# Second product of T on 66 columns, split parameter loads, a joint last group and a new order

**Profiler page.** One profiled execution on the slowest core, in us unless ns is written; L12 is line 12 of the kernel. 1 busy time (PEld: TensorE's weight loads), 2 busy tenths in 40 slices (PEclk: granted clock), 3 DMA queues, 4 the chain that ended last, 5 costly groups with the idle time before them and its releaser, 6 DMA issues.

```text
span 128.8 us, 3669 instructions
## 1 busy us (share of the span) xinstructions
PE 120.6 (94%) x1072; PEld 118.0 (92%) x1072; DVE 96.7 (75%) x393; ACT 100.5 (78%) x437; POOL 72.2 (56%) x130
## 2 busy tenths in 40 slices
PE   6979799999999999999999999999999999999940
PEld 6857799999999999999999999999999999989940
DVE  1687599999987897979867767867877769875640
ACT  3388679997989999989887889878786979884440
POOL 7465565876993689169669554454433434562250
PEclk9999999999999999999999999999999999999995
DMA  0337333300000010100010001010101010110112
GB/s 28 94 100 217 112 110 99 101 25 5 3 0 8 0 41 3 41 5 20 20 46 3 20 20 25 20 43 0 33 15 39 7 34 8 41 43 21 45 28 74
DMA packets 10242, 5.14 MB, mean 40 GB/s; under 512 B 880, under 2 KB 10224, under 8 KB 10224
## 3 DMA queue, kind: packets, MB, share of 16 engines
q1 hardware_dynamic: 10088, 4.85, 13.6%
q10 hardware_dynamic: 136, 0.07, 0.2%
HBM read 2.82 MB, written 2.10 MB: 38 GB/s over the span
## 4 chain that ended last, share of the span: by engine, by line
PE 83%; SPq 7%; DMA 3%; DVE 1%; ACT 1%; issue 1%; POOLq 0%; POOL 0%
PE ps_down L1316 16%; PE ps_ffn L1303 9%; PE ps_ffn L1305 8%; PE ps_y L1285 6%; PE ps_y L1273 6%; PE ps_chain L1281 6%; PE ps_pq L1371 5%; PE ps_tgn L1333 5%; SPq L274 5%; PE ps_tgn L1340 4%; PE ps_pq L1349 4%; PE ps_pq L1356 3%; DMA down_i<-L_ffn_w_down_dram 3%; PE ps_ffn L1385 3%; PE ps_pq L1363 3%; PE ps_tgn L1327 2%
## 5 line engine op out<-in xcount | busy, mean ns | idle before, releaser
L324 POOL TENSOR_TENSOR rstd<-meansq,neg_half 128x2 f32<-128x2 f32 (+1 forms) x51 | 34.7, 684 | 36.8 <-ACT squares L456 36.5
L1316 PE MATMUL ps_down<-downT,h 128*128 128x128 f32 x180 | 24.2, 277 | 0.0
L1316 PEld LDWEIGHTS ps_down<-downT,h 128*128 128x128 f32 x180 | 21.9, 192 | 0.2 <-DVE X L941 0.2
L461 ACT ACTIVATE silu<-ps_ffn 128x256 f32<-128x256 f32 (+1 forms) x48 | 18.1, 379 | 4.7 <-PE ps_ffn L1305 3.5
L853 DVE SCALAR_TENSOR_TENSOR h<-ps_ffn,silu 128x256 f32<-128x256 f32 (+1 forms) x48 | 19.2, 408 | 3.3 <-ACT silu L461 3.0
L1303 PE MATMUL ps_ffn<-x3hi,gateT 128*128 128x256 f32 (+1 forms) x48 | 16.7, 349 | 0.4 <-DVE h L853 0.4
L330 POOL TENSOR_TENSOR rstd<-var,neg_half 128x2 f32<-128x2 f32 (+1 forms) x17 | 12.2, 716 | 5.7 <-DVE var L870 5.6
L847 DVE SCALAR_TENSOR_TENSOR UT<-ps_chain,neg_c,UT 128x128 f32<-128x128 f32 x31 | 10.7, 345 | 5.4 <-PE ps_chain L1281 5.1
L340 POOL TENSOR_SCALAR xs<-xn 128x256 f32<-128x256 f32 (+1 forms) x17 | 13.8, 819 | 1.2 <-ACT xn L482 1.1
L1303 PE MATMUL ps_ffn<-x3hi,upT 128*128 128x256 f32 (+1 forms) x48 | 13.5, 282 | 0.0
L1305 PE MATMUL ps_ffn<-x3lo,upT 128*128 128x256 f32 (+1 forms) x48 | 13.5, 281 | 0.0
(11 more groups left out here) (154 smaller groups left out, 349.8 us busy)
## 6 DMA issues: line engine op xcount, KB each, us to landing
out_dram<-X SPq DMA_DIRECT2D x32, 64.0 KB
X<-L_attn_x_dram SPq DMA_DIRECT2D x31, 64.0 KB
gate_i<-L_ffn_w_gate_dram SPq DMA_DIRECT2D x1, 192.0 KB, 2.8
up_i<-L_ffn_w_up_dram SPq DMA_DIRECT2D x1, 192.0 KB, 3.0
down_i<-L_ffn_w_down_dram SPq DMA_DIRECT2D x1, 192.0 KB, 3.8
X<-L_attn_x_dram ACTq DMA_DIRECT2D x1, 64.0 KB
w_rows<-L_attn_W_dram SPq DMA_DIRECT2D x1, 64.0 KB, 2.3
w_rows<-L_attn_Wkv_dram SPq DMA_DIRECT2D x1, 64.0 KB, 2.1
```

The lines of the kernel that those rows point to most:

```text
L324: g.tensor_tensor(rstd[i][:, cols], meansq[i][:, cols], neg_half[:, js], ALU.pow).then_inc(rstd_done[i], 1)
L461: s.activation(silu[ffn_buffer(c)][t][:, chunks(j), :], tile_bank(c, t, j)[:, chunks(j), :], ACT.Silu, scale=QSCALE * SQRT_D).then_inc(sil ...
L1316: last = mm(down_rows(c, j), h[ffn_buffer(c)][t][:, j, :], downT[:, t, :], start=(t == 0), stop=(t == HT - 1))
```

**Starting point.**

- median of 3 runs: 130.24 us (129.88 to 130.25)
- profiled execution, its span: 130.51 us, 128.8 us
- TensorE (PE) busy: 120.6 us (94%)
- ScalarE (ACT) busy: 100.5 us (78%)
- VectorE (DVE) busy: 96.7 us (75%)
- GpSimd (POOL) busy: 72.2 us (56%)
- mean granted TensorE clock: 0.989 of full speed

**Reference program.**

```python
v = einsum('bsd,ed->bse', xn, Wkv[d:]) + bkv[d:]      # xn = layernorm(x)
def step(W, inp):                                     # over the 256 steps
    xt, vt = inp
    y = xt @ W.T
    gW = 2/(b*d) * ((y - vt).T @ xt)
    return W - eta * gW, y
x = x + layernorm(ys)
h = silu(layernorm(x) @ wg.T) * (layernorm(x) @ wu.T)  # int32 weights / 127, hidden 384
x = x + layernorm(h @ wd.T)
```

**Patch.** The second product of T computes 66 rows instead of 96 and writes columns 64 to 127 of its bank; the third then writes columns 0 to 63. The four attention parameters are loaded by ScalarE's queue instead of SyncE's, eta with a semaphore of its own; each FFN matrix has its own semaphore. The two masks are stored once and broadcast. The last group's gate, up, silu and product run for both chunks at once, in other banks. The stores of chunks 29 and 31 are issued by ScalarE. One warming matmul is left out. The lists of calls of all engines are reordered (cut here to the start and end of TensorE's, and parts of ScalarE's).

```diff
-            sp.dma_start(eta_col[:], eta.partition_broadcast(P)).then_inc(attn_params_loaded, 16)
-            sp.dma_start(w_rows[0][:], w0).then_inc(attn_params_loaded, 16)
-            sp.dma_start(w_rows[1][:], wkv[D:2 * D, :]).then_inc(attn_params_loaded, 16)
-            sp.dma_start(b_col[:], bkv[0, D:2 * D].rearrange("(p o) -> p o", o=1)).then_inc(attn_params_loaded, 16)
...
+            def store_last(n):
+                act.wait_ge(out_done, n + 1)
+                act.dma_start(out_rows[:, :, n, :], X[:, n, 0:D]).then_inc(last_stored, 16)
...
+            act.dma_start(eta_col[:], eta.partition_broadcast(P)).then_inc(eta_loaded, 16)
+            act.dma_start(w_rows[0][:], w0).then_inc(attn_params_loaded, 16)
+            act.dma_start(w_rows[1][:], wkv[D:2 * D, :]).then_inc(attn_params_loaded, 16)
+            act.dma_start(b_col[:], bkv[0, D:2 * D].rearrange("(p o) -> p o", o=1)).then_inc(attn_params_loaded, 16)
             act.wait_ge(consts, 6)
             s.activation(table_probe[:], neg_half[:], ACT.Silu)
+            scale_masks()
+            evict_xt(0)
             sum_weights()
-            evict_xt(0)
-            scale_masks()
             evict_xt(1)
...
-            def ffn_weights(i):
-                dve.wait_ge(ffn_params_loaded, 3 * 16)
+            def cast_weights(i):
+                dve.wait_ge((gate_loaded, up_loaded, down_loaded)[i], 16)
...
             def t_second(u):
                 pe.wait_ge(p_added, u + 1)
                 for j in pairs(u):
-                    last = mm(pq(u)[0:NSQ_COLS, j, 0:HALF], Nsq[u % SLOTS][:, j, :], TT[u][:, j, HALF:P],
+                    last = mm(pq(u)[0:QQ_COLS, j, HALF:P], Nsq[u % SLOTS][:, j, 0:QQ_COLS], TT[u][:, j, HALF:P],
                               start=True, stop=True)
...
             keep_warm(10)
             x_transposed(0)
-            keep_warm(1)
             x_transposed(1)
             gram(0)
             gram(1)
             setup(0)
             n_squared(0)
             setup(1)
+            n_squared(1)
+            x_transposed(2)
             t_first(0)
-            n_squared(1)
+            t_first(1)
+            gram(2)
             t_second(0)
-            x_transposed(2)
-            t_first(1)
+            t_second(1)
+            x_transposed(3)
+            ffn_weights(0)
...
+            down(13, 0)
+            xn3_transposed(15, 0)
+            down(13, 1)
             gate_up(14, 0)
+            xn3_transposed(15, 1)
             gate_up(14, 1)
-            xn3_transposed(15, 0)
             gate_up(14, 2)
-            down(13, 0)
-            down(13, 1)
-            gate_up(15, 0, 0)
-            xn3_transposed(15, 1)
-            gate_up(15, 1, 0)
-            gate_up(15, 2, 0)
-            gate_up(15, 0, 1)
-            gate_up(15, 1, 1)
+            gate_up(15, 0)
+            gate_up(15, 1)
+            gate_up(15, 2)
             down(14, 0)
             down(14, 1)
-            gate_up(15, 2, 1)
             down(15, 0)
             down(15, 1)
```

More of the change, by code:

```diff
@@ L180, in place, with tile_bank, xn3t_rows, down_at @@
             return u, n - UNITS[u].start
[L183 to L189, removed]
+        def tile_bank(c, t):
+            if c == LAST:
+                return (ps_pq, ps_chain, ps_ffn[0])[t]
+            if c == LAST - 1:
+                return (ps_ffn[0], ps_ffn[1], ps_tgn)[t]
+            return ps_ffn[t % 2]
+        def xn3t_rows(j):
+            return ps_ffn[1][:, 0:GC, :] if j is None else ps_y[j][:, 2:3, :]
+        def down_at(c, j):
+            if c == LAST:
+                return ps_y[j], 0
+            if c == LAST - 1:
+                return (ps_down, ps_ffn[1])[j], 0
+            return ps_down, GC * j
         def down_rows(c, j):
-            return ps_y[j][:, 0, :] if c == LAST else ps_down[:, GC * j, :]
+            bank, at = down_at(c, j)
+            return bank[:, at, :]
         def padded(bank, at):
@@ L294, in _ @@
                 store(n)
-            for n in range(CHUNKS - 2 * GC, CHUNKS):
+            for n in (CHUNKS - 4, CHUNKS - 2):
                 store(n)
-            sp.wait_ge(stored, 16 * CHUNKS)
+            sp.wait_ge(stored, 16 * (CHUNKS - 2))
+            sp.wait_ge(last_stored, 16 * 2)
         @block.gpsimd
@@ L365, in _ @@
             inverse_root(0, 3)
-            shift_xn(4)
+            shift_xn(5)
+            i_plus_nt(5)
+            rstd_of_x(8)
             inverse_root(1, 2)
-            i_plus_nt(5)
-            shift_xn(5)
             inverse_root(1, 3)
+            rstd_of_x(9)
+            i_plus_nt(6)
             inverse_root(2, 2)
-            i_plus_nt(6)
-            rstd_of_x(8)
+            rstd_of_x(10)
             shift_xn(6)
-            rstd_of_x(9)
+            shift_xn(7)
+            inverse_root(2, 3)
@@ L400, in _ @@
             inverse_root(6, 2)
-            inverse_root(7, 2)
+            rstd_of_x(15)
             inverse_root(3, 4)
             inverse_root(6, 3)
+            rstd_of_x(16)
             i_plus_nt(11)
+            inverse_root(7, 2)
+            shift_xn(14)
+            inverse_root(4, 4)
             inverse_root(7, 3)
[L406 to L410, removed]
+            i_plus_nt(12)
+            shift_xn(15)
@@ L447, in _ @@
+            inverse_root(14, 4, 1)
             inverse_root(15, 4, 0)
@@ L567, in _ @@
+            evict_q(0)
+            evict_q(1)
+            evict_xt(3)
+            write_xn(4)
             evict_kt(0)
-            evict_xt(3)
-            evict_q(1)
+            evict_nsq(2)
+            ffn_weights(0)
             evict_e(0, 0)
-            evict_nsq(2)
-            write_xn(4)
-            ffn_weights(0)
             evict_xt(4)
+            write_xn(5)
+            evict_q(2)
             evict_kt(1)
-            evict_q(2)
-            write_xn(5)
+            ffn_weights(1)
@@ L578, in _ @@
+            take_y(0, 0)
             evict_e(0, 1)
             evict_nsq(3)
-            take_y(0, 0)
+            evict_nsq(4)
             evict_kt(2)
-            ffn_weights(1)
-            evict_nsq(4)
+            take_y(0, 1)
+            write_xn(6)
+            evict_xt(5)
             evict_e(1, 0)
-            take_y(0, 1)
             evict_q(3)
-            evict_xt(5)
-            write_xn(6)
+            evict_q(4)
+            square_x2(0)
+            write_xn(7)
+            evict_e(1, 1)
@@ L632, in _ @@
             square_x2(3)
+            write_xn(11)
             silu_tile(2, 0)
+            evict_q(7)
+            silu_tile(2, 1)
+            take_y(4, 1)
+            evict_nsq(8)
             evict_e(5, 0)
[L635 to L639, removed]
-            take_y(5, 0)
[L641 to L645, removed]
+            write_xn(12)
@@ L646, in _ @@
+            evict_xt(9)
+            silu_tile(2, 2)
+            evict_x3hi(3)
+            evict_kt(7)
+            evict_e(5, 1)
+            take_y(5, 0)
+            square_ffn(1)
+            square_x2(4)
+            silu_tile(3, 0)
+            silu_tile(3, 1)
+            evict_nsq(9)
+            evict_q(8)
             take_y(5, 1)
-            evict_kt(7)
-            square_x2(4)
             evict_e(6, 0)
-            square_ffn(1)
-            silu_tile(3, 0)
-            write_xn(11)
@@ L653, in _ @@
-            evict_nsq(9)
-            silu_tile(3, 1)
-            evict_q(8)
-            evict_e(6, 1)
[L657 to L663, removed]
-            evict_e(7, 0)
+            write_xn(13)
+            silu_tile(3, 2)
+            evict_xt(10)
+            evict_x3hi(4)
+            take_y(6, 0)
+            evict_kt(8)
+            evict_e(6, 1)
@@ L665, in _ @@
+            square_ffn(2)
             square_x2(5)
             silu_tile(4, 0)
-            square_ffn(2)
+            evict_nsq(10)
             silu_tile(4, 1)
-            evict_nsq(10)
+            evict_e(7, 0)
             evict_q(9)
+            evict_xt(11)
+            take_y(6, 1)
+            write_xn(14)
+            evict_x3hi(5)
+            silu_tile(4, 2)
+            square_ffn(3)
             evict_e(7, 1)
-            write_xn(13)
-            evict_xt(11)
-            silu_tile(4, 2)
@@ L701, in _ @@
             silu_tile(6, 2)
-            evict_xt(13)
+            evict_e(9, 0)
+            evict_kt(11)
+            take_y(8, 1)
+            take_y(9, 0)
+            square_ffn(5)
             evict_e(9, 1)
-            take_y(9, 0)
-            evict_x3hi(7)
+            evict_nsq(13)
             square_x2(8)
-            evict_kt(11)
-            square_ffn(5)
             silu_tile(7, 0)
             silu_tile(7, 1)
+            evict_q(12)
+            evict_xt(14)
             evict_e(10, 0)
@@ L848, in update_u, with h_tile @@
                                        op0=ALU.mult, op1=ALU.add).then_inc(u_updated, 1)
-            def h_tile(c, t, j=None):
-                dve.wait_ge(silu_done, nth_tile(c, t, j))
-                up = slice(GC + chunks(j).start, GC + chunks(j).stop)
```

(348 more changed lines are left out.)

654 lines of the change are left out of this document (310 added, 344 removed).

**Forecast.** The prediction took TensorE to bound the kernel from about 16 us to the last down product. It summed 130.2 - 1.1 - 1.2 - 1.0 + 0.5 - 0.1 = 127.4 us, range 126.0 to 129.2.

**Outcome.** Run time went down by 2.4%.

The kernel after the change takes 127.37 us (median of four runs, 125.96 to 127.69) against 130.06 us (129.85 to 130.25). The ratio is 0.9764, 95% interval 0.973 to 0.9799.

What follows compares the result with a forecast made beforehand.

Steps and rivals of the forecast that it cites:

- Second product of T: In TensorE's stream: with 66 instead of 96 weight columns, 0.07 us less for each of 15 pairs, about 1.1 us.
- Joint last group: Last group's gate and up products: 12 matmuls of 256 columns instead of 24 of 128, 1.2 us less.
- Head: Before about 16 us: earlier loads and separate cast waits shorten TensorE's gaps, including 0.80 us for gate weights; 1.0 us taken.
- New wait at the end: Last chunk's transpose comes only about 2.7 us after its add of Wv, normalizations need longer; 0.5 us of wait added.
- Stores by two queues: At the kernel's end: issuing the last stores from two queues gives perhaps 0.1 us.
- feared gaps by ScalarE and VectorE: TensorE's stream: new order makes it wait repeatedly for these busy engines, over 3 us lost, 131 us; slower given 0.09.

**Why the prediction was right in its total, and where three of its steps missed.**

The main cause of the measured 2.7 us is that TensorE, the engine that bounds this kernel from about 16 us on, has about 2.35 us less to do. Both parts were isolated. With the 66-column second product alone, the stretch from one common matmul at 14.95 us to the last down product took 107.17 instead of 108.34 us, 1.17 us less. In the changed kernel with TensorE's gaps in the head filled by six warming matmuls, splitting the last group's gate and up matmuls again took that group from 1.53 to 2.71 us, and the kernel from 126.30 to 127.57 us.

**Second product of T, forecast 1.1 us: right.** A pair's step went from 0.31 to 0.23 to 0.24 us (in the changed kernel two of 15 pairs took 0.29 and 0.30 us). The medians showed only 0.74 us for this part alone (129.43 against 130.17 us), with an interval of 0.5 to 1.3 us; runs at a mean granted clock of 1.000 differ by 0.9 to 1.1 us (128.90 against 129.84 and 129.96 us). The Trainium skill, "TensorE: Matmul & The Clock Gate", section "LDWEIGHTS (loading the stationary operand)", states that a weight load takes a time set by the number of columns, about columns / 1.2 in ns. By that an estimate for 96 and 66 columns is 80 and 55 ns; the trace, which records each of these matmuls as two, has 78 and 60 ns per record (0.31 and 0.24 us for four), so it agrees within 5 ns.

**Joint last group, forecast 1.2 us: right,** measured as 1.18 us in the chain (2.71 against 1.53 us).

**Head, forecast 1.0 us earlier: this step failed for the kernel as it is.** The reasoning on loads and waits was near: with TensorE's gaps in the head filled by warming matmuls, the last down product ended at 119.67 us against 123.29 before, 3.62 us earlier. Taking off 1.17, 1.18 and 0.15 us (the next point) leaves 1.1 us for head and order, a remainder and not isolated as a whole; separate waits of the casts are 0.3 to 0.5 us of it: with each cast waiting for all three FFN matrices again the filled kernel took 126.64 us, against 126.30 us and, in the same set with all stores on one queue, 126.15 us. But the prediction looked at the head's waits alone and not at TensorE's clock. Parameters issued behind an x load on ScalarE's queue made the bias land at 7.33 us; ScalarE stood, TensorE was busy 2.13 of the 4 us from 5 to 9 us (3.41 before), and from 9.35 to 12.7 us the granted clock was at 1.2 GHz. That cost 1.0 us of stream: with the gaps filled the clock stayed at 2.4 GHz and the kernel took 126.30 us instead of 127.37. It ate the head's gain almost whole. How much of the gaps is due to the late bias stays open: with the parameters issued by SyncE again, TensorE waited 2.1 us for a normalized chunk instead, the clock fell too, and the kernel took 127.71 us.

**New wait at the end, forecast 0.5 us slower for the last chunk's transpose: wrong.** TensorE's idle time from 110 to 118 us fell from 0.40 to 0.25 us. After the change the last chunk was normalized at 115.49 us and TensorE took it up at 116.08 us. The prediction added up the chain's latency but did not see that the stream ahead of it was long enough. Idle time does not show every delay: six down matmuls at 113.67 us took 1.17 us where the next six took 0.67 us, so about 0.5 us was lost there. The kernel before had such a delay too (twelve took 1.57 us at 116.78 us, 1.34 us at 109.03 us), so the 0.15 us is rough.

**Stores by two queues, forecast 0.1 us: undersized, and for the wrong reason.** From the last result to the end took 2.94 instead of 3.43 us. With all stores on SyncE's queue the filled kernel took 126.15 us, no more than the 126.30 us with two queues, measured in another set. By the traces, what helped is that the results of chunks 28 and 29 no longer come late and together: with one queue issuing ended 0.69 us after the last result, before the change 1.31 us after it. No run put the old spacing back alone. The Trainium skill, "Trainium Kernel Development and Optimization", section "Key Constraints", says that issuing DMAs from several engines at once saves only the sequencer's issue time. The runs agree: with issues of about 0.65 us and results 0.66 us apart, nothing was left to save.

So the total of 127.4 us was right by luck, because misses cancelled (and the terms as written add up to 127.3 us): the head gave 0.1 instead of 1.0 us, while the end had 0.15 us less wait instead of 0.5 us more, and the stores brought 0.5 instead of 0.1 us. The head's 0.1 us is a remainder, 1.1 us less the 1.0 us of low clock, so it is no test of the parts that 1.17 + 1.18 + 0.1 + 0.15 + 0.5 makes 3.1 us, the difference of the two profiled spans (128.8 and 125.7 us); the medians of all runs differ by 2.7 us. The feared gaps by ScalarE and VectorE did not come: TensorE was busy without a gap from 30 to 110 us.

**What to carry to other kernels.**

Where one engine's stream sets the end, price a cut by what one step holds the stream in the chain of work, not by busy time; the two such sums held here to a tenth of a microsecond. When loads or calls in the head are moved, look at the idle time of TensorE that the move leaves as well as at the waits it takes away: here gaps of 0.26, 0.52 and 0.95 us between 5 and 9 us were followed by 3.3 us at half the clock. Before adding a queue for the last stores, see whether the results come spaced by less than an issue.

**What the runs showed of the hardware that had not been expected.**

Six warming matmuls in gaps that stay gaps shortened the kernel by 1.1 us and drew its runs together, 126.26 to 126.35 us against 125.96 to 127.69. How long TensorE was busy from 5 to 9 us did not alone decide whether the clock fell: the old head kept 2.4 GHz with 3.41 of 4 us busy in its profile, while the same head with the 66-column product, 3.48 us busy, was at 1.2 GHz from about 10.2 to 13.5 us. There the low clock filled 0.80 us that the old head otherwise waits for the gate weights. What tips the clock in such a case stays open. It also differs between runs of one kernel: of thirteen runs of the kernel before the change, the three with a mean granted clock of 0.977 took 130.59 to 130.78 us and the two with 1.000 took 129.84 and 129.96 us, though one with 0.994 took 130.56 us.
